# A macaron block on one core: reordering the start and the end of the state-space stage, filler transposes in its tail, and the expert weights fetched inside the routing phase

## The edit

Ahead of the loop: both blocks of the convolution of chunk 0 come before the transpose and first matmuls of the FFN of chunk 1; the tanh of that FFN and the copy of C are put behind most of the softplus of chunk 0; the softplus sum, delta, u and two shifts go from GpSimd to VectorE; the square root and the scale of `norm 1` of chunk 1 move behind the first four decays and the first drive, and its transpose from ahead of the loop to its second round. Behind the loop: the last two shifts are made on VectorE, and TensorE gets 68 transposes of the identity into a free bank, in groups of 4 or 24, between the steps. The fetch phase is gone: SyncE issues the same seven loads in the block of the first routing phase.

```diff
@@ gpsimd
             def make_shift(k, c):
                 pool.wait_ge(rstd_ready[k], c + 1)
                 pool.tensor_tensor(shift[k][:, :], mv[k][:, :, 0], rstd[k][:, :], ALU.mult).then_inc(shift_steps[k], 1)
-                pool.wait_ge(shift_steps[k], c + 1)
+                pool.wait_ge(shift_steps[k], c - 1 if k == 1 else c + 1)
                 pool.tensor_scalar(shift[k][:, :], shift[k][:, :], -1.0, None, ALU.mult).then_inc(norm_ready[k], 1)
...
-            make_shift(1, 0)
             rest(0)
-            low_part(0, 0)
-            make_delta(0, 0)
-            make_u(0, 0)
-            make_shift(1, 1)
             rest(1)
             for i in range(TILES):
                 read_state(i)
...
-            make_shift(2, CHUNKS - 1)
-            make_shift(3, CHUNKS - 1)
@@ scalar
             def split_bc(m):
+                split_b(m)
+                take_c(m)
+
+            def split_b(m):
                 act.wait_ge(bc_summed, m + 1)
                 if m >= 2:
                     act.wait_ge(b_spread, PER * (m - 1))
                 act.activation(bc[:, m % 2, :], bank[0:2 * BC, 1, :], ACT.Copy).then_inc(bc_split, 1)
+
+            def take_c(m):
                 act.wait_ge(c_stored, 16 * m)
                 act.activation(c_own[:, :], bank[0:BC, 1, :], ACT.Copy).then_inc(c_copied, 1)
...
             root(0, 1)
             normalise(0, 1)
             act.wait_ge(consts, 2)
+            silu(0, 0, 0)
+            silu(0, 1, 4)
             copy_turned(0, 1)
-            silu(0, 0, 0)
             relu(0, 1)
             square(0, 1)
-            silu(0, 1, 4)
-            tanh(0, 1)
             take_low(0)
-            split_bc(0)
+            split_b(0)
             softplus_exp(0, 0)
             softplus_excess(0, 0)
+            tanh(0, 1)
+            take_c(0)
             softplus_ln(0, 0)
-            root(1, 1)
             act.wait_ge(neg_a_ready, 1)
             for i in range(AHEAD):
                 decays(i)
+            root(1, 1)
+            normalise(1, 1)
             skip_term(0)
-            normalise(1, 1)
             copy_turned(1, 1)
             split(1)
@@ vector
+            def shift_now(k, c):
+                dve.wait_ge(rstd_ready[k], c + 1)
+                dve.scalar_tensor_tensor(out=shift[k][:, :], in0=mv[k][:, :, 0], scalar=-1.0, in1=rstd[k][:, :],
+                                         op0=ALU.mult, op1=ALU.mult).then_inc(norm_ready[k], 1)
+
+            def delta_now(m, blk):
+                k = 2 * m + blk
+                dve.wait_ge(ln_ready, k + 1)
+                dve.wait_ge(excess_added, k + 1)
+                dve.tensor_tensor(low_bits[:, blk, :], ln[:, blk, :], low_bits[:, blk, :], ALU.add)\
+                    .then_inc(ln_added, 1)
+                dve.wait_ge(ln_added, k + 1)
+                dve.wait_ge(ramp_ready, k + 1)
+                dve.tensor_tensor(delta[:, m % 2, blk, :], delta[:, m % 2, blk, :], low_bits[:, blk, :],
+                                  ALU.add).then_inc(delta_ready, 1)
+                dve.wait_ge(delta_ready, k + 1)
+                dve.tensor_tensor(u[:, m % 2, blk, :], delta[:, m % 2, blk, :], xc[:, m % 2, blk, :],
+                                  ALU.mult).then_inc(u_ready, 1)
+
+            def excess_now(m, blk):
+                k = 2 * m + blk
+                dve.wait_ge(excess_ready, k + 1)
+                dve.tensor_tensor(low_bits[:, blk, :], ex[:, blk, :], low_bits[:, blk, :], ALU.add)\
+                    .then_inc(excess_added, 1)
...
             scale(1, 0)
+            shift_now(1, 0)
             dve.wait_ge(gate_exp, 2)
...
             bc_low(0)
+            excess_now(0, 0)
             ffn_add(0, 1)
             stats(1, 1)
-            scale(1, 1)
+            delta_now(0, 0)
             for i in range(TILES):
                 drive(i)
+                if i == 0:
+                    scale(1, 1)
+                    shift_now(1, 1)
                 scan(i)
...
             scale(2, p)
+            shift_now(2, p)
             ffn_add(1, p)
             stats(3, p)
             scale(3, p)
+            shift_now(3, p)
@@ tensor
             for k in range(2):
                 for part in range(2):
                     conv(0, 0, k, part, 0)
-            turn_norm(0, 1)
-            ffn_k(0, 1)
             for k in range(2):
                 for part in range(2):
                     conv(0, 1, k, part, 4)
+            turn_norm(0, 1)
+            ffn_k(0, 1)
             pe.wait_ge(w_rest_in, 16 * len(g.rest_weights))
-            ffn_r(0, 1)
             project_low(0)
             project_bc(0)
             project_dt(0, 0)
+            ffn_r(0, 1)
+            project_dt(0, 1)
             ffn_v(0, 1)
-            project_dt(0, 1)
             pe.wait_ge(pick_steps, 4)
             spread(0)
             project_z(0, 0, BANK_POST)
-            turn_norm(1, 1)
             for i in range(TILES):
...
+                if i == 1:
+                    turn_norm(1, 1)
                 if i == 3:
                     project_z(0, 1, BANK_Z)
...
             for k in range(TILES - LAG, TILES):
                 accumulate(k)
+            def keep_busy(count):
+                for _ in range(count):
+                    pe.transpose(bank[:, BANK_DRIVE, 0:P], ident[:, :], ident[:, :])
+
             p = CHUNKS - 1
+            pe.wait_ge(scanned, TILES)
+            keep_busy(4)
             turn_back(2 * p + 1, BANK_POST)
+            keep_busy(4)
             project_out(p)
+            keep_busy(24)
             turn_norm(2, p)
+            keep_busy(4)
             ffn_k(1, p)
+            keep_busy(4)
             ffn_r(1, p)
+            keep_busy(4)
             ffn_v(1, p)
+            keep_busy(24)
             turn_norm(3, p)
@@ routing and program
-def load_experts_phase(nc, g, A):
-
-    with Scope(nc, "fetch") as s:
-        block = s.block()
-
-        @block.sync
-        def _(sp):
-            for dst, name in g.late_weights:
-                sp.dma_start(dst, A[name]).then_inc(g.late_loaded, 16)
...
-def moe_route_phase(nc, g, tag):
+def moe_route_phase(nc, g, tag, A=None):
...
+        if A is not None:
+            @block.sync
+            def _(sp):
+                for dst, name in g.late_weights:
+                    sp.dma_start(dst, A[name]).then_inc(g.late_loaded, 16)
...
-        load_experts_phase(nc, g, A)
-        moe_route_phase(nc, g, "route0")
+        moe_route_phase(nc, g, "route0", A)
```

## The program it belongs to

```python
x = x + 0.5 * ffn(layernorm(x))            # token-shift FFN: r = sigmoid(xr W_r), k = relu(xk W_k)^2, r * (k W_v)
x = x + ssm(layernorm(x))                  # two causal convolutions, then a selective state-space scan
x = x + 0.5 * ffn(layernorm(x))
x = x + 0.5 * moe(layernorm(x))            # 8 experts, the best 2 of each token
x = x + attention(rms_norm(layernorm(x)))  # 8 heads, causal
x = x + 0.5 * moe(layernorm(x))

def ssm(h):                                # 4 sequences of 1024 tokens, 128 channels, 256 inner channels
    x, z = h W_in;  xc = gate0 * silu(conv1(x)) + gate1 * silu(conv2(x))
    dt_low, B, C = xc W_x
    delta = softplus(dt_low W_dt + b_dt)
    state[n] = exp(delta * A[n]) * state[n] + delta * B[n] * xc      # 16 states n, a scan over time
    return ((sum_n state[n] * C[n] + D * xc) * silu(z)) W_out
```

## Where the time went without the edit

| | |
|---|---|
| median of 3 runs | 2080.69 us |
| the profiled execution, its span | 2084.32 us, 2082.6 us |
| TensorE, VectorE, ScalarE, GpSimd busy | 83%, 65%, 49%, 39% |
| first scan, last scan of the first stage | 62.04 us, 697.87 us |
| its last instruction, first of the routing | 728.89 us, 736.36 us |
| granted TensorE clock, 20 to 35 / 35 to 45 / 45 to 60 / 60 to 70 us | 0.66 / 1.00 / 0.95 / 0.50 |
| granted TensorE clock, 700 to 712 / 712 to 720 / 720 to 730 / 730 to 745 us | 0.78 / 0.67 / 0.71 / 0.50 |
| DMA, 730 to 745 / 745 to 760 / 760 to 780 us | 327 / 131 / 1 GB/s |

### One profiled run, no edit

The page is one execution under the profiler, slowest core; times in us unless marked ns, Lnnn a source line. Parts: engine busy times, 40 slices in busy tenths (PEclk is TensorE's granted clock), DMA queues, the critical chain, the costliest instruction groups (busy, mean ns, idle before and its releaser), DMA issues. The chain is left out here.

```text
span 2082.6 us, 38888 instructions
## 1 busy us (share of the span) xinstructions
PE 1735.2 (83%) x11130; PEld 1412.0 (68%) x11131; DVE 1359.3 (65%) x2948; ACT 1021.1 (49%) x2217; POOL 804.4 (39%) x881
## 2 busy tenths in 40 slices
PE   6799989889888637887289999999999999549883
PEld 4556646656555436777279988988988988538772
DVE  3688888888899454332657677677767767573334
ACT  5967776777674314554234334333334334225551
POOL 0675775766766226777100010010010000057772
PEclk9879889889886757999589999999999999759997
DMA  2333333333334131111300000000000000101115
GB/s 78 91 112 102 111 100 109 110 97 120 109 106 127 47 136 36 48 48 41 81 1 1 0 0 0 0 0 0 0 0 0 0 0 0 41 13 49 48 49 136
DMA packets 83024, 111.69 MB, mean 54 GB/s; under 512 B 11546, under 2 KB 44766, under 8 KB 82432
## 3 DMA queue, kind: packets, MB, share of 16 engines
q1 hardware_dynamic: 72864, 91.39, 15.0%
q0 software_dynamic: 9216, 17.85, 3.2%
q10 hardware_dynamic: 864, 1.51, 0.2%
HBM read 95.76 MB, written 15.99 MB: 54 GB/s over the span
## 5 line engine op out<-in xcount | busy, mean ns | idle before, releaser
L1948 ACT ACTIVATE attn_probs<-attn_ps_s,attn_neg_max 128x128 f32<-128x128 f32 (+7 forms) x258 | 190.8, 740 | 368.9 <-DVE attn_neg_max L1986 283.3
L468 POOL TENSOR_TENSOR taps_in<-mac_state,mac_c_all 128x512 f32<-128x512 f32 x256 | 325.8, 1276 | 118.3 <-DVE mac_state L886 99.5
L1871 PE MATMUL attn_ps_o<-attn_v,attn_pT 128*128 x2304 | 303.4, 277 | 2.3 <-issue 1.4
L1871 PEld LDWEIGHTS attn_ps_o<-attn_v,attn_pT 128*128 128x128 f32 x2304 | 277.5, 192 | 7.8 <-issue 5.8
L1845 PE MATMUL attn_ps_s<-attn_xk,attn_y 128*128 (+1 forms) x1158 | 268.0, 359 | 1.1 <-ACT attn_probs L1948 1.1
L1986 DVE TENSOR_REDUCE attn_neg_max<-attn_ps_s 128x1 f32<-128x128 f32 (+7 forms) x258 | 194.2, 753 | 75.2 <-PE attn_ps_s L1847 73.4
L1795 POOL CAST attn_m<-attn_m_all 128x256 fp32r (+1 forms) x33 | 13.2, 401 | 547.1 <-PE attn_ps_p L1815 544.9
L1616 ACT ACTIVATE experts_hT<-experts_ps_h,experts_b 128x128 f32<-128x128 f32 x576 | 164.6, 369 | 104.2 <-PE experts_ps_h L1583 104.2
L1845 PEld LDWEIGHTS attn_ps_s<-attn_xk,attn_y 128*128 128x128 f32 x1158 | 195.4, 191 | 26.4 <-issue 1.3
L873 DVE TENSOR_TENSOR mac_bank<-mac_u,mac_bank 128x512 f32<-128x512 f32 x256 | 175.2, 684 | 57.1 <-PE mac_bank L1089 54.0
L1094 PE MATMUL mac_bank<-ident,taps_in 128*128 128x128 f32 x1024 | 193.9, 327 | 13.6 <-POOL taps_in L468 13.6
(11 more groups left out here) (251 smaller groups left out, 2876.6 us busy)
## 6 DMA issues: line engine op xcount, KB each, us to landing
mac_c_all<-c_rows SPq DMA_DIRECT2D x256, 256.0 KB, 3.2
combine_rows<-expert_rows SPq DMA_DIRECT2D x32, 256.0 KB, 4.9
w<-in_w SPq DMA_DIRECT2D x2, 2048.0 KB, 9.9
experts_xs<-token_rows,source POOLq DMA_INDIRECT x144, 2.5
expert_rows<-experts_ys,target POOLq DMA_INDIRECT x144, 2.3
x<-in_hidden SPq DMA_DIRECT2D x8, 256.0 KB, 5.8
token_rows<-mac_stage SPq DMA_DIRECT2D x8, 256.0 KB, 3.7
token_rows<-ln_stage SPq DMA_DIRECT2D x8, 256.0 KB, 2.7
```

What stands on the lines that cost most here:

```text
L468: pool.tensor_tensor(read[:, i % READS, :], state[:, i % STATES, :], c_all[:, i % CSLOTS, :], ALU.mult)\
L1871: last = pe.matmul(ps_o[:, 0:D], pT[:, s % 2, j * P:(j + 1) * P], v[:, G % 2, j, (s // TB) * D:(s // TB + 1) * D], start=(j == 0), stop=(j ...
L1948: act.activation(probs[:, s % 2, 0:n], ps_s[:, s % 2, 0:n], ACT.Exp, bias=neg_max[:, s % 2:s % 2 + 1], accum_out=row_sum[:, s % 4:s % 4 + ...
```

## Timing with the edit

New time over old: 0.9978, so close to no change.

| | before | after |
|---|---|---|
| median | 2081.11 us (20 runs, 2078.2 to 2085.27) | 2077.54 us (20 runs, 2072.45 to 2080.63) |
| ratio, 95% interval | | 0.9978 (0.9971 to 0.9986) |
| profiled execution, span | 2084.32 us, 2082.6 us | 2074.28 us, 2072.5 us |
| last scan | 697.87 us | 698.03 us |
| first logits matmul of the routing | 736.40 us | 728.61 us |

The kernel is 3.6 us faster by the medians, where 9.3 us had been forecast; the ratio's interval is 2.9 to 6.0 us. The two profiled executions lie 10 us apart, far more than the medians: 7.8 us up to the first matmul of the routing and 2.3 us behind it. Single executions of this kernel scatter by some us, so the trace tells where an instruction stands, and the medians tell what it is worth.

A forecast was written before the change was run, and what follows sets the result against it. The prediction took the kernel to be bound where engines work one after another: ahead of the scan loop, behind it and at the routing's barrier. 4.7 + 3.2 + 0.9 + 0.5 = 9.3 us saved gave 2071.4 us, range 2066 to 2077.

The forecast's parts named there:

- the fetch phase: Between the stage's loads and the routing: without this phase the routing's first matmul starts where the loads did, 4.7 us earlier.
- the tail: Behind the scan loop: 2.7 us for TensorE's clock, less 0.3 for fillers, plus 0.8 for two shifts: 3.2 us saved.
- the head: Ahead of the scan loop: first scan later, near 65.4 us, second earlier, near 67.3; 0.9 us counted as gained.
- the routing's logits: Start of the routing: the logits may keep TensorE's full clock briefly, 0.5 us saved.
- 24 fillers: Tail: these transposes need 2.7 us at full clock and fit TensorE's 4.91 us of idle time.
- The clock, counted at 2.4 us net: Tail: TensorE's higher clock counted as 2.7 us saved, less 0.3 us for fillers in the way.
- the two shifts without GpSimd: Tail: making two shifts without GpSimd saves 0.8 us.
- the ceilings named for full clock: Whole tail at full clock, some 4.5 us: projection 1.8, first FFN matmuls 1.8, two transposes 0.5 each.
- Its first half: Head: the late square root holds the first scan to near 65.4 us; the second, not awaiting the transpose, comes near 67.3.
- the convolution of chunk 1 then binds: Head, after the second scan: this convolution sets the pace, so only 0.9 us is counted as gained.
- The forecast's way to slower: Tail and head: fillers never lift the clock (+4 us), late root delays the loop 3.7 us; about 2083 us; slower 0.03.

## Afterwards

### Why the forecast of 9.3 us missed, and where the rest went

The forecast summed four terms: 4.7 us for the fetch phase, 3.2 us for the tail, 0.9 us for the head and 0.5 us for the routing's logits, 2071.4 us in all. The kernel came to 2077.54 us from 2081.11.

The main cause of the miss is the head, the work ahead of the scan loop and in its first rounds. Among other moves there the change puts a square root on ScalarE behind the first four exponentials. That breaks a run of exponentials in two: a table load of 1.28 us for the root and another of 1.28 us to return, just ahead of a stretch where ScalarE is busy 9.9 of 10 us. With only that line put back, the change ran at 0.9957 of the kernel before (0.9944 to 0.9971, medians 2076.01 against 2084.44 us), instead of 0.9978 (0.9971 to 0.9986) and 0.9982 (0.9973 to 0.9991) in two measurements of the change as it is. The late root in the kernel before, together with the normalising, the scale and the transpose that follow it, cost 0.14% (1.0005 to 1.0023), 3.2 us by the medians. Fetch and tail together, with the old head, gave 0.9962 (0.9948 to 0.9975), 7.9 us. Set against the 4.6 and 3.8 us of the whole change, the head took 3 to 4 us of it back, by the middles of intervals that are each 3 to 6 us wide.

Point by point:

- **The fetch phase, 4.7 us: right.** From the stage's last copy to the logits 7.51 us became 2.81, a difference of 4.70. With this part alone the kernel took 2077.59 us against 2084.75 on its chip (ratio 0.9973, 0.9961 to 0.9985). The seven loads, issued beside the logits, delayed nothing that could be seen: the logits took 13.79 us in both traces.
- **The tail, 3.2 us: right in its sum and its two terms, less so in the parts of the first.** From the last scan to the last copy 31.02 us became 27.77. With the tail alone the ratio was 0.9982 (0.9973 to 0.9991). The step was that 24 fillers take 2.7 us, fit the gap and lift the clock; they took 2.78 us. The clock, counted at 2.4 us net, gave 2.5, and the two shifts without GpSimd, counted at 0.8, gave 0.8. Of the ceilings named for full clock, the output projection gave 1.5 us of 1.8 (3.55 to 2.05 us), the first transposes 0.46 of 0.5, the first FFN matmuls only 0.5 of 1.8 and the last transposes nothing of 0.5, as the clock had fallen there. The step from 4.5 us at full clock to the 2.7 that were counted had no rows behind it, and that the total fits is partly luck. Dividing the row of eight transposes at full clock (1.09 us) would also have made the 24 fillers 3.3 us. The Trainium skill ("TensorE: Matmul & The Clock Gate", What's actually happening) says that the array's clock is throttled by default and that activity releases it. The trace agrees: from 705 to 710 us the granted clock was 0.80 before and 1.00 with the fillers.
- **The logits at full clock for a while, 0.5 us: wrong, 0.** They took 13.79 us before and after. TensorE stood idle for 2.71 us ahead of the last transposes, and those already ran at the lower clock (1.11 us for four, against 0.66), as did the logits (granted 0.50 from 730 to 745 us).
- **The head, 0.9 us gained: wrong, and this step decides.** Its first half held: the first scan was placed at 65.4 us and came at 65.19, the second at 67.3 and came at 67.10. The failed step is the next: "the convolution of chunk 1 then binds, so I count 0.9 us". The convolution does bind, but the step took it to be where it had been, and the change itself makes it late. The forecast followed the late square root into VectorE, where it holds the scale, and put at nothing what it does to ScalarE's own queue: the second softplus went from 69.48 to 72.16 us, the silu that frees the accumulator of the next convolution from 86.28 to 88.95. The same 2.7 us stand in both places, since that engine is full in between. In four traces (the change, its head alone, the late root in the kernel before, the root put back) the eleventh scan starts 3.65 or 3.66 us behind that silu. By the seventeenth scan the lead of 1.5 us was a lag of 2.0. The forecast's way to slower did name a delay of 3.7 us from the late root, but as one through VectorE, whose late first scan was made good by the second.

The two loads, 1.28 us each, are the larger part of the delay: from the first of the four exponentials to the second softplus 3.16 us more pass, 2.56 of them loads and 0.30 the root itself, and 0.48 us come off as that exponential started earlier, which leaves 2.68. The Trainium skill has the rule that an exponential and a square root lie in different table sets, so that alternating them costs a load at each change ("ScalarE: Activation LUTs", Table sets: the hidden batching unit). The trace agrees: a load of 1.28 us stands before the root (63.27) and one before the next exponential (69.62). The same page of the Trainium skill (What ACT_TABLE_LOAD costs) puts a switch at about 2.66 us with a drain; here the load is recorded as 1.28 us, and the work behind it starts at once (load at 69.62, first exponential at 70.91), so the measured 1.3 us per switch is what counts.

TensorE's clock is a rival that was not separated from the queue. In the first traces the clock from 70 to 80 us was granted at 0.72 before and 0.54 after, and the lead of 1.5 us at the fourth scan was a lag of 1.1 us at the sixth, before the late silu: VectorE waited 3.56 us for a spread, behind four matmuls that took 2.05 us instead of 1.17. In the second trace of the change the clock was back sooner (0.86), the ninth scan was early, and the same late silu held the eleventh, so early clock alone does not save the time. With 44 more fillers in the head the change ran at 0.9960 (0.9946 to 0.9973) beside 0.9982 (0.9973 to 0.9991) for the change as it is on the same chip. Those intervals touch, the silu stayed late in that kernel, and its seventeenth scan was no earlier (85.52 us from the normalising of chunk 0 that the table below starts at, against 84.55 and 86.21). The two are also coupled: in the second trace a late ScalarE left TensorE idle for 2.38 us before one convolution, and the four matmuls behind that took 2.07 us instead of 1.20.

What stays open is how the delay reaches the end of the loop, and how large it is there. Places in us, from the start of the normalising of chunk 0 ahead of its state-space layer (where the shift of that normalising is made on VectorE, this start is itself about 0.4 us sooner):

| kernel traced | 17th scan | 65th scan | last scan |
|---|---|---|---|
| before | 81.99 | 201.91 | 674.58 |
| late loads alone | 82.08 | 202.05 | 674.71 |
| tail alone | 82.05 | 202.04 | 674.70 |
| tail and late loads | 82.67 | 202.64 | 675.79 |
| the change | 84.55 | 202.62 | 675.26 |
| the change, once more | 86.21 | 206.19 | 679.36 |
| head alone | 84.53 | 201.71 | 674.90 |
| late root in the kernel before | 84.92 | 202.14 | 675.38 |
| the change with 44 more fillers | 85.52 | 202.62 | 675.71 |
| the change with the root put back | 81.13 | 200.48 | 676.22 |

Every kernel with the late root is 2.5 to 4.2 us behind at the seventeenth scan. By the 65th four of the five are within 0.7 us of the kernel before, and at the last scan they are 0.3 to 1.1 us behind, no more than the kernel with tail and late loads and the old head (1.2 us); the fifth is 4.8 us behind. With the root put back the kernel is 0.9 us ahead at the seventeenth scan and 1.6 us behind at the last, and yet it has the lowest ratio; its traced execution was the slowest of its five. So the path from the queue to the scans is shown for the first twenty scans only. That the root's place costs time at the end rests on the timed executions, and they don't size it well: the head alone gave 1.0003 (0.9994 to 1.0012), a loss of at most 2.5 us, while the comparison with and without the head says 3 to 4.

### What to carry to other kernels

Before moving an activation in ScalarE's queue, read which tables its neighbours use: a root between exponentials is two loads of 1.28 us, and they are free only where that engine waits anyway. When a critical instruction is moved, follow it on each engine that it passes, the one that executes it first of all, and look at that engine's busy share in the 20 us that follow: at 99% the delay of 2.7 us was handed on whole over that stretch here, though most traces had made it up some 45 scans later. Behind the loop, where engines work in turn, the terms for the late loads and the tail came out within 0.1 us; in the first rounds of a loop that four engines share, and where the clock of a later step was only guessed (the first FFN matmuls, the last transposes, the logits), they did not.

### What the chip showed that was not expected

The same kernel reached its last scan 4.07 us later in one trace than in another, taken on another chip (702.10 against 698.03 us), though it had been 2.36 us ahead at the ninth scan (85.94 against 88.30). At the eleventh, behind a wait of 2.38 us and four matmuls at the lower clock, it was 1.62 us behind (94.23 against 92.61), and by the 64th 3.55 us (226.12 against 222.57). Whether the chip has a part in this was not tested. A transpose filler takes 0.12 us (24 in 2.78 us, from 705 to 710 us at a granted clock of 1.00), so filling an idle gap of 4.9 us is cheap. Transposes alone also bring the clock up: while TensorE worked through 44 of them ahead of the loop, the granted clock went from 0.50 (62 to 64 us) to 0.98 (64 to 66 us).
